# Adding the row bias to a whole 128x2048 slab in one GpSimd operation from step 4 on

**Trace summary.** The page is one execution under the profiler, slowest core; times in us unless marked ns, Lnnn a source line. Parts: engine busy times, 40 slices in busy tenths (PEclk is TensorE's granted clock), DMA queues, the critical chain, the costliest instruction groups (busy, mean ns, idle before and its releaser), DMA issues.

```text
span 2810.1 us, 37668 instructions
## 1 busy us (share of the span) xinstructions
PE 2801.1 (100%) x12361; PEld 2314.4 (82%) x12361; DVE 2282.6 (81%) x2341; ACT 1448.4 (52%) x1922; POOL 904.1 (32%) x663
## 2 busy tenths in 40 slices
PE   9999999999999999999999999999999999999999
PEld 7788888888888888888888888888888888888887
DVE  7978888888888887888878888888788887888885
ACT  6655455545555455545554555545554555545541
POOL 3523313223133232332323313323233232331331
PEclk9999999999999999999999999999999999999999
DMA  9775566666666666666666666566665766667641
GB/s 218 187 174 143 142 162 149 154 140 155 156 156 140 147 156 157 146 140 158 153 155 140 153 153 160 140 146 157 154 149 140 159 153 155 140 148 161 155 127 63
DMA packets 448396, 424.44 MB, mean 151 GB/s; under 512 B 32496, under 2 KB 316144, under 8 KB 448368
## 3 DMA queue, kind: packets, MB, share of 16 engines
q1 hardware_dynamic: 448368, 424.08, 64.6%
HBM read 289.67 MB, written 134.34 MB: 151 GB/s over the span
## 4 chain that ended last, share of the span: by engine, by line
PE 97%; DVE 1%; DMA 1%; issue 0%; ACT 0%; SPq 0%; POOL 0%; DVEq 0%; ACTq 0%
PE y_ps L911 16%; PE y_ps L912 16%; PE y_ps L913 16%; PE r_ps L1039 16%; PE r_ps L1040 16%; PE r_ps L1041 16%; DMA blk_ring<-in_x_dram 0%; DVE state L756 0%; DMA state<-in_L_conv_W_lif_dram 0%; DVE xT L711 0%; ACT xT L415 0%; DVE xT_ps L688 0%; DVE nat_ring L762 0%; DVE state L740 0%; ACT unused L439 0%
## 5 line engine op out<-in xcount | busy, mean ns | idle before, releaser
L360 POOL TENSOR_TENSOR nat_ring<-nat_ring,b_rec_bc 128x512 f32<-128x512 f32 x512 | 834.6, 1667 | 4.7 <-DMA nat_ring<-in_x_dram 4.4
L1039 PE MATMUL r_ps<-wr,gated 128*128 128x512 f32 x2036 | 792.6, 389 | 1.3 <-DVE gated L745 1.1
L1041 PE MATMUL r_ps<-wr,gated 128*128 128x512 f32 x2036 | 792.1, 389 | 0.0
L1040 PE MATMUL r_ps<-wr,gated 128*128 128x512 f32 x2036 | 792.1, 389 | 0.0
L911 PE MATMUL y_ps<-xT,wl 128*128 128x512 f32 x2028 | 789.6, 389 | 0.4 <-DVE xT L717 0.2
L913 PE MATMUL y_ps<-xT,wl 128*128 128x512 f32 x2028 | 789.0, 389 | 0.0
L912 PE MATMUL y_ps<-xT,wl 128*128 128x512 f32 x2028 | 789.0, 389 | 0.0
L415 ACT ACTIVATE xT<-xT_ps 128x1024 fp32r<-128x1024 f32 x248 | 255.2, 1029 | 910.5 <-DVE xT_ps L688 910.5
L745 DVE SCALAR_TENSOR_TENSOR gated<-state,xT 128x1024 fp32r<-128x1024 f32 x512 | 660.1, 1290 | 17.4
L345 POOL TENSOR_TENSOR rstd<-var_eps,minus_half 128x2 f32<-128x2 f32 (+1 forms) x67 | 46.8, 699 | 1825.4 <-ACT unused_stat L462 1765.8
L740 DVE TENSOR_TENSOR state<-y_ps,state 128x512 f32<-128x512 f32 x510 | 347.1, 681 | 305.3 <-PE y_ps L913 305.3
(11 more groups left out here) (110 smaller groups left out, 1102.0 us busy)
## 6 DMA issues: line engine op xcount, KB each, us to landing
blk_ring<-in_x_dram SPq DMA_DIRECT2D x508, 256.0 KB, 5.8
nat_ring<-in_x_dram SPq DMA_DIRECT2D x127, 1024.0 KB, 8.8
out_dram<-nat_ring SPq DMA_DIRECT2D x127, 1024.0 KB, 4.4
sums_all<-sums_dram SPq DMA_DIRECT2D x60, 128.0 KB, 5.2
squares_all<-squares_dram SPq DMA_DIRECT2D x60, 128.0 KB, 5.5
blk_ring<-in_L_conv_tr_mx_dram SPq DMA_DIRECT2D x8, 256.0 KB, 8.2
nat_ring<-in_L_conv_tr_mx_dram SPq DMA_DIRECT2D x8, 256.0 KB, 9.8
nat_ring<-in_x_dram SPq DMA_DIRECT2D x4, 256.0 KB, 3.5
```

The costliest lines, as they stand in the source:

```text
L360: nc.gpsimd.tensor_tensor(rows, rows, b_rec_bc[:], ALU.add).then_inc(residual_ready, 1)
L1039: nc.tensor.matmul(r_bank(b, q, j), lo[:, k, cols], wr[:, 0, k, :], start=k == 0, stop=False)
L1040: nc.tensor.matmul(r_bank(b, q, j), hi[:, k, cols], wr[:, 1, k, :], start=False, stop=False)
L1041: last = nc.tensor.matmul(r_bank(b, q, j), hi[:, k, cols], wr[:, 0, k, :], start=False, stop=k == C - 1)
```

**Old kernel.**

- median time of the runs: 2811.64 us
- the profiled execution's own time: 2811.95 us
- its span: 2810.1 us, granted clock 1.000
- TensorE matmul (PE) busy: 2801.1 us, 100%, 12361 instructions
- VectorE (DVE) busy: 2282.6 us, 81%
- ScalarE (ACT) busy: 1448.4 us, 52%
- GpSimd (POOL) busy: 904.1 us, 32%
- chain that ended last: PE 97%, DVE 1%, DMA 1%

**Computes.**

```python
xn  = group_norm(x)                         # 4 groups over the batch axis, for each time step
inp = einsum('tbnd,de->tbne', xn, W_lif) + b_lif
def step(mem, i_t):
    mem = mem + (i_t - mem) / 2.0
    sp = (mem - 1.0 > 0)                    # value of the spike function
    return mem * (1.0 - sp), sp
_, sp_seq = scan(step, tr_mx, inp)
rec = einsum('tbnd,dp->tbnp', xn * (1.0 - sp_seq), W_rec) + b_rec
out = x + rec
```

**Change tried.** From step 4 on, GpSimd makes one addition for the four row parts of a slab. The bias row, 128x512, is read four times through a broadcast view. The wait on the load of the slab is the same as before; the semaphore that `output` waits for rises by 4 at the end of the operation in place of 1 at the end of each of four. The slabs of the steps ahead of that keep the four operations.

```diff
+            def add_bias_to_slab(b, q):
+                pool.wait_ge(nat_loaded[q % SLOTS], nat_count(b, q))
+                slab = nat_ring[q % SLOTS]
+                nc.gpsimd.tensor_tensor(slab[:], slab[:], b_rec_bc[:].unsqueeze(1).broadcast_to([P, TPP, D]),
+                                        ALU.add).then_inc(residual_ready, TPP)
+
             def step(b, q):
                 if spreads_pair(b, q) or is_step(b, q, 4):
                     scales(b, q + 2)
                 if has(b, q, 1):
-                    for j in range(TPP):
-                        add_bias(b, q + 1, j)
+                    add_bias_to_slab(b, q + 1)
```

**Predicted.** TensorE was taken to bound the kernel; a 5.0 us VectorE delay against 2.1 us of slack stalls it 2.9 us a pair, sixty pairs adding 174 us to 2811.6 us, or 2986 us. Forecast: 2982 us, range 2870 to 3040 us.

**Effect.** The kernel now needs 4.4% more time.

The changed kernel takes 2935.52 us, the median of 6 runs (2934.39 to 2936.73), against 2811.98 us for the kernel before beside it (also 6 runs): a ratio of 1.044, interval 1.0429 to 1.045. That is 123.5 us slower. The prediction was 2982 us, within 2870 to 3040 us.

What follows compares the result with a forecast made beforehand.

Steps and rivals of the forecast that it cites:

- TensorE bounds the kernel: Whole kernel: TensorE busy 2801.1 of 2810.1 us, with 96 matmuls and about 21.76 us a step.
- the saved GpSimd operations buy nothing: GpSimd additions: GpSimd is busy 32% and its sums are needed much later, so fewer operations there gain no time.
- a gate or reset and a GpSimd addition keep each other out for one whole instruction: VectorE operations with both inputs in SBUF against GpSimd additions: an exclusive wait; reset 1.21 us alone, 2.31 us in the burst.
- operations which read PSUM keep their length: VectorE operations reading PSUM during the GpSimd burst: claimed not to lengthen.
- The length of a slab in one operation: Merged GpSimd addition: about 4.9 us a slab, holding VectorE that long.
- The delay of VectorE: Gate and reset in the two-slab burst: VectorE 5.0 us late, with no idle time to catch up before the step's last gate.
- The slack of the last gate: Last gate of the step: ended at 1534.37, needed by TensorE at 1536.5, so 2.1 us of slack.
- the stall: TensorE before the last gate of the step: stalls 2.9 us once in two steps.
- The sixty pairs: Pairs of steps over the run: sixty, making 174 us of loss together.
- The sum of the prediction: Whole kernel: 2811.6 + 174 = 2986 us, while the stated forecast was 2982 us.
- The way to "not slower": GpSimd's long addition: the wait is handed over about every 1.3 us, TensorE stays full, 2811 us; within 0.2% given 12%.
- The other rival: Burst: only one of two slabs meets a VectorE operation; delay about 2.8 us, near 2855 us; no separate chance given.

**Why the slowdown was foreseen, and why it came out smaller than forecast.**

The main cause: the long GpSimd addition makes VectorE's gate and reset wait for it, and once in two steps TensorE then runs out of slack before the last gate. Slack is the time by which that gate could come later without TensorE waiting for it. GpSimd adds two slabs back to back once in a pair of steps, and such a stretch is called a burst here. Counted from the start of the burst, the last gate of the step ends 3.87 us later than before, and TensorE loses 1.91 us in a pair of steps. With the same long addition started only after the second gate of each step, where it meets only VectorE operations that read or write PSUM, the kernel took 2812.0 us in place of 2935.5 us.

- That TensorE bounds the kernel and that the saved GpSimd operations buy nothing was right. GpSimd's busy time fell by 171.6 us, and no kernel with merged additions came out faster than before by more than the noise.
- That a gate or reset and a GpSimd addition keep each other out for one whole instruction was right. The prediction had it from a reset of 2.31 us inside a burst against 1.21 us outside. After the change the first gate of a burst took 3.42 us (1.23 us alone) and the reset 5.03 us, and it goes both ways: the second slab, 4.62 us alone, is on record for 5.6 us as it waits for the gate. That operations which read PSUM keep their length was right as well: output and addition of the state took 0.68 and 0.69 us inside the burst. The Trainium skill, SBUF — State Buffer, section "SBUF: two separate sides", states the rule: a VectorE instruction with two SBUF inputs and a GpSimd instruction that reads SBUF take turns, the one that starts first holds the shared ports for its whole instruction, and the other fully blocks. The traces agree, in both directions.
- The length of a slab in one operation was put at 4.9 us; it is 4.62 us. The Trainium skill, GPSIMD Engine Reference, section "Elementwise — side-by-side cycle accounting", gives 4497 ns for an addition of 2048 float32 elements, close to the 4.62 us here.
- The delay of VectorE was the mis-sized term: 5.0 us forecast, 3.76 us measured at the second gate of the burst and 3.87 us at the last gate of the step. Of the 1.24 us up to the second gate, about 0.86 us lie before the end of the reset: the wait of the first gate and that of the reset each came out about 0.4 us shorter than the sum had them, mostly from the shorter slabs. The other 0.37 us is a wait that was left in the sum by mistake: before the change the second gate itself met the burst and took 1.60 us; after it the burst is over by then, and it takes 1.23 us.
- The slack of the last gate was put at 2.1 us; it is 1.96 us (3.87 - 1.91), and nearly all of the difference is the 0.13 us from the end of the gate to the start of the matmul. This error went the other way. Together the stall was put at 2.9 us a pair and is 1.91 us.
- The sixty pairs were nearly right as a count. From the burst at 163.3 us in the trace before to the last one there are 59 intervals with 1.92 us each, 113.4 us. The first burst with long operations costs 4.8 us: there the reset (5.33 us) and a gate (4.91 us) meet the two slabs nearly from their start. The last one, with three slabs, costs 5.6 us. With 1.3 us less in the part ahead of the change these make the 122.5 us between the two spans. Sixty times 1.91 us alone would be 115 us.
- The sum of the prediction came to 2986 us, and its last line said 2982 us without a reason; nothing hangs on the 4 us.
- The way to "not slower", that the wait is handed over about every 1.3 us whatever the instruction's length, did not happen: the reset waited 3.8 us (5.03 less 1.22). The other rival, that only one of the two slabs meets a VectorE operation (a loss under 1 us a pair, near 2855 us), did not happen either. It was weighed too simply: with the first slab of a burst alone merged the kernel took 2812.6 us, with the second alone 2899.8 us, 1.46 us a pair. It matters which one, as the short additions behind a long one let VectorE in between.

What stays open: that two SBUF inputs are what makes an operation wait was read from which operations grew and which did not. One `tensor_tensor` with two SBUF inputs, 1.79 us beside GpSimd against 0.64 to 0.69 us for those of its size with an input in PSUM, speaks for it and against the kind of operation as the reason. No run moved an input of the gate to PSUM.

**What to carry to other kernels.**

Operations saved on an engine off the critical path bought nothing here, and the length of its instructions cost 4.4%. Before merging additions on GpSimd, look for VectorE operations with two SBUF inputs that run meanwhile. Each of them may wait for a whole merged instruction; add up these waits and compare the sum with the slack of what TensorE needs next. If a long addition is wanted, start it by a semaphore at the head of a stretch where VectorE works with PSUM (2812.0 us here), or cut it so that VectorE gets in between (2812.4 us with two halves a slab). The tell-tale in a profile is a line whose mean duration is above that of its undisturbed instances.

**What the runs showed of the hardware.**

The exclusion is not booked as waiting. It lengthens the instruction that is kept out: VectorE's busy time rose by 265.8 us with the same instructions, and the chain of the changed kernel gives GpSimd 0% and VectorE 25%, though it is GpSimd's long additions that hold VectorE up. A busy share that rises from 81% to 87% was here a wait.

Between two GpSimd additions that stand back to back, a VectorE operation that waited got in first, every time in the bursts shown: after the first slab the gate ran and the second slab waited about 1 us for it. So the length of one instruction, not of the burst, set the wait.

The additions have shortest durations of 1.282 us for 512 columns (kernel before), 2.397 us for 1024 (two halves a slab) and 4.616 us for 2048 (changed kernel), the first without and the other two with a broadcast view. The steps are 1.115 us for 512 columns more and 2.219 us for 1024 more, which leaves an estimated 0.17 us for each operation whatever its size; the four merged into one save 0.51 us (4 x 1.282 - 4.616), and the view adds nothing that shows.
